# Batch 0's features as whole fp32 products, and the last batch's attention formed turned, in a graph network block on eight cores

### What does this kernel compute?

```python
h = relu(layernorm(x))                                    # x: [32, 256, 256]
x = x + deg * (h @ Wi.T + b) + adj @ (h @ Wj.T)           # first layer
h = relu(layernorm(x))
Wh = einsum('bnf,hfo->bhno', h, W_heads)                  # "features", 4 heads of 256
f1, f2 = (Wh * a1).sum(-1), (Wh * a2).sum(-1)
attn = softmax(where(adj > 0, leaky_relu(f1[:, None] + f2[None, :]), -1e9))
h = concat_heads(elu(attn @ Wh))                          # [N, 1024]
W2h = h @ W_out                                           # "layer2": one more head, called LAST (4)
out = elu(softmax(where(adj > 0, leaky_relu(g1[:, None] + g2[None, :]), -1e9)) @ W2h)
ffn = relu(out @ w1 + b1) @ w2 + b2
x = x + layernorm(ffn + out) * gamma + beta
```

### What does the change do?

Batch 0's features are formed as whole fp32 products of the loaded weights `wv` with a whole `h2t_w`, which shares memory with `ff`; the low part of batch 0's h2t is no longer made, and VectorE writes the logits only after these products. Chunk 0 has its 8 head columns in products of their own. The four matmuls of zeros ahead of the features go. For units 3 and 4 the second attention is formed turned: VectorE makes a diagonal matrix of the inverse sums, a matmul with it turns and normalises the probabilities at once, and the head's output comes out already transposed, so that the transposes of the output, their copies and GpSimd's sum with b2 go; b2 is added by a product of a row of ones, the residual by products with the identity. All banks and the orders of all four engines are new; the diff below shows the beginnings of the orders on TensorE, ScalarE and VectorE and the end of TensorE's.

```diff
@@ -94,6 +94,7 @@
         w2h_s = split("w2h", [P, NT, D])
         z_all = sb("z_all", [P, H + 1, NT * N])
         p_all = sb("p_all", [P, H + 1, NT * N])
+        diag = sb("diag", [P, NT, P])
@@ -112,6 +113,7 @@
         adj_i = p[LAST].bitcast(I32)
         adj_f = ob2
         adj_n = ff
+        h2t_w = ff
         wv = z_all[:, :, :].rearrange("p h n -> p (h n)")[:, 0:DT * WVN].rearrange("p (k n) -> p k n", k=DT)
         wo = hh_all[:, 0:H, :].rearrange("p h (k n) -> p (h k) n", k=DT)
         junk = p_all[:, 0:H, :].rearrange("p h (t n) -> p (h t) n", t=2)
@@ -119,21 +121,21 @@
 
         bank = ctx.enter_context(nc.psum_tensor("bank", [P, 8, 512], F32))
@@ -198,6 +200,12 @@
 
             return i if b == 0 else b + NT - 1
 
+        TURNED_UNITS = range(BATCHES - 1, BATCHES - 1 + NT)
+
+        def diagonal_made(u):
+
+            return TURNED_UNITS[0] + 2 * (u - TURNED_UNITS[0] + 1)
+
         def head_landed(h):
 
             return (heads_in[h], 16) if h < H - 2 else (heads_in[H - 2], 32)
@@ -218,6 +226,7 @@
 
 
         WHOLE_FIRST = 2
+        WHOLE_FEATURES = 1
         WHOLE_OUT = range(BATCHES - 1, BATCHES - 1 + NT)
         WHOLE_UNITS = range(BATCHES - 1, BATCHES - 1 + NT)
@@ -579,6 +586,22 @@
 
             def features(c, b):
 
+                if b < WHOLE_FEATURES:
+                    for h in heads_of_chunk(c):
+                        pe.wait_ge(*head_landed(h))
+                    if c == 0:
+                        pe.wait_ge(columns1_ready, COLUMNS1)
+                    pe.wait_ge(h2t_hi, b + 1)
+                    first = NF if c == 0 else 0
+                    outs = []
+                    for i in range(NT):
+                        lhs = [h2t_w[:, f, i * P:(i + 1) * P] for f in range(DT)]
+                        dst = bank[:, BANK_WH[c][b] + i, :]
+                        if c == 0:
+                            outs.append((dst[:, 0:NF], True, [(lhs[f], wv_columns[:, f, :]) for f in range(DT)]))
+                        outs.append((dst[:, first:CW], c > 0, [(lhs[f], wv[:, f, c * CW + first:(c + 1) * CW]) for f in range(DT)]))
+                    whole_products(outs).then_inc(wh_psum[c], 1)
+                    return
                 for j in sorted({h * WV_CHUNKS // H for h in heads_of_chunk(c)}):
                     pe.wait_ge(wv_lo[j], 1)
                 if c == 0:
@@ -587,7 +610,7 @@
                 outs = [(bank[:, BANK_WH[c][b] + i, 0:CW], True,
                          [(parts(h2t_s, slice(None), f, slice(i * P, (i + 1) * P)),
                            parts(wv_s, slice(None), f, slice(c * CW, (c + 1) * CW))) for f in range(DT)]) for i in range(NT)]
-                products(outs, "lhs", h2t_lo, b + 1).then_inc(wh_psum[c], 1)
+                products(outs, "lhs", h2t_lo, b + 1 - WHOLE_FEATURES).then_inc(wh_psum[c], 1)
 
             def rows_of(k, b):
 
@@ -601,6 +624,14 @@
 
             def turn_p(h, u):
                 pe.wait_ge(p_ready[h] if h == LAST else pn_ready[h], u + 1)
+                if h == LAST and u in TURNED_UNITS:
+                    pe.wait_ge(rinv_ready[h], diagonal_made(u))
+                    _, ts, _, n = unit(u)
+                    for j in range(NT):
+                        last = nc.tensor.matmul(tiles(BANK_PT[h][u])[:, j, n], p[h][:, ts[0], j * P:(j + 1) * P], diag[:, ts[0], :],
+                                                start=(j == 0), stop=(j == NT - 1))
+                    last.then_inc(pt_psum[h], 1)
+                    return
                 turn_over(tiles(BANK_PT[h][u]), p[h], unit_of(h, u)[1]).then_inc(pt_psum[h], 1)
 
             def head_out(h, u):
@@ -611,6 +642,12 @@
                     pe.wait_ge(w2h_hi if whole else done, b + 1)
                 pe.wait_ge(pt_hi[h], u + 1)
                 outs = []
+                if h == LAST and u in TURNED_UNITS:
+                    i = ts[0]
+                    outs = [(tiles(BANK_PV[h][u])[:, i, c * P:(c + 1) * P], c == 0,
+                             [(w2h_w[:, j, c * P:(c + 1) * P], pt_w[:, j, i * P:(i + 1) * P]) for j in range(NT)]) for c in range(DT)]
+                    whole_products(outs).then_inc(pv_psum[h], 1)
+                    return
                 for i in ts:
                     if h == LAST:
                         terms = [(pt_w[:, j, i * P:(i + 1) * P], w2h_w[:, j, :]) if whole else
@@ -652,17 +689,32 @@
                     pe.wait_ge(late_in, LATE_IN)
                 else:
                     pe.wait_ge(ffn_lo, 1)
-                pe.wait_ge(ot_hi, u + 1)
+                if u in TURNED_UNITS:
+                    pe.wait_ge(hh_ready[LAST], u + 1)
+                else:
+                    pe.wait_ge(ot_hi, u + 1)
                 outs = [(tiles(BANK_FF[u])[:, i, n], i == 0,
                          [(w1_f[:, f, i * P:(i + 1) * P], ot_w[:, f, n]) if whole else
                           (parts(w1_s, slice(None), f, slice(i * P, (i + 1) * P)), parts(ot_s, slice(None), f, n))
                           for f in range(DT)]) for i in range(DT)]
                 (whole_products(outs) if whole else products(outs, "rhs", ot_lo, u + 1)).then_inc(f_psum, 1)
 
+            def add_bias(u):
+
+                pe.wait_ge(late_in, LATE_IN)
+                nc.tensor.matmul(tiles(BANK_Y[u])[:, unit(u)[1][0], :], ones_row[:, :], b2_r[0:1, :], start=True, stop=False)
+
             def add_residual(u):
 
                 ts = unit(u)[1]
                 pe.wait_ge(constants, CONST_IDENT)
+                if u in TURNED_UNITS:
+                    i = ts[0]
+                    pe.wait_ge(hh_ready[LAST], u + 1)
+                    for c in range(DT):
+                        nc.tensor.matmul(tiles(BANK_Y[u])[:, i, c * P:(c + 1) * P], ot_w[:, c, i * P:(i + 1) * P], ident[:, :],
+                                         start=False, stop=False)
+                    return
                 pe.wait_ge(ob2_ready, u + 1)
                 for i in ts:
                     nc.tensor.matmul(tiles(BANK_Y[u])[:, i, :], ident[:, :], ob2[:, i, :], start=(i == ts[0]), stop=False)
@@ -684,39 +736,38 @@
 
             warm_up(14, 0)
             turn_adjacency()
+            spread_a(0)
             gathered(0)
             turn_h1(0)
+            pe.wait_ge(degrees, 2)
+            spread_a(1)
             spread_bias()
-            spread_a(0)
             own_products(0)
             neighbour_products(0)
-            spread_a(1)
+            pe.wait_ge(deg_b_ready, 2)
+            gathered(1)
+            pe.wait_ge(x1_ready, 1)
+            turn_h1(1)
             spread_a(2)
-            pe.wait_ge(degrees, 2)
-            turn_h1(1)
-            gathered(1)
+            spread_a(3)
             own_products(1)
-            spread_a(3)
             neighbour_products(1)
-            pe.wait_ge(deg_b_ready, 2)
+            turn_h2(0)
+            pe.wait_ge(columns1_ready, 1)
             gathered(2)
-            turn_h2(0)
-            pe.wait_ge(x1_ready, 1)
+            pe.wait_ge(columns1_ready, 2)
             turn_h1(2)
-            pe.wait_ge(columns1_ready, 1)
-            warm_up(2, 4)
-            warm_up(2, 4)
-            pe.wait_ge(columns1_ready, 3)
             features(2, 0)
+            pe.wait_ge(x1_ready, 2)
+            features(0, 0)
             features(1, 0)
             pe.wait_ge(h1t_lo, 1)
-            features(0, 0)
+            rows_of(0, 0)
+            pe.wait_ge(aht_lo, 1)
             own_products(2)
-            pe.wait_ge(aht_lo, 1)
-            rows_of(0, 0)
             pe.wait_ge(wh_lo[2], 1)
+            rows_of(1, 0)
             turn_h2(1)
-            rows_of(1, 0)
             neighbour_products(2)
             pe.wait_ge(z_ready[0], 1)
             gathered(3)
@@ -725,16 +776,16 @@
             pe.wait_ge(wh_lo[1], 1)
             features(0, 1)
             own_products(3)
+            neighbour_products(3)
             rows_of(0, 1)
-            neighbour_products(3)
+            rows_of(1, 1)
+            pe.wait_ge(x1_ready, 3)
...
@@ -857,18 +904,17 @@
             pe.wait_ge(hh_ready[3], 4)
             add_residual(2)
             pe.wait_ge(hh_ready[2], 4)
+            add_bias(3)
+            pe.wait_ge(y_ready, 2)
             ffn_hidden(2)
-            pe.wait_ge(y_ready, 2)
+            pe.wait_ge(ex_ready[4], 3)
             turn_p(4, 3)
-            pe.wait_ge(ex_ready[4], 3)
+            pe.wait_ge(z_ready[2], 5)
+            add_bias(4)
             turn_p(4, 4)
             head_out(4, 3)
             head_out(4, 4)
             ffn_output(2)
-            pe.wait_ge(f_full, 3)
-            turn_out(3)
-            pe.wait_ge(z_ready[2], 5)
-            turn_out(4)
             ffn_hidden(3)
             ffn_hidden(4)
             add_residual(3)
@@ -977,7 +1023,9 @@
                 for c in range(CHUNKS):
                     act.wait_ge(wh_psum[c], b)
                 act.wait_ge(h2t_psum, b + 1)
-                nc.scalar.activation(h2t_s[0][:, :, :], tiles(BANK_H2T[b]), ACT.Relu).then_inc(h2t_hi, 1)
```

(171 more changed lines are left out.)

175 lines of the change are left out of this document (81 added, 94 removed).

### What does the profiler show before the change?

How to read it: one execution, slowest core, us unless ns; L and a number is a source line. 1 busy time by engine, 2 the same in 40 slices (tenths; PEclk the granted TensorE clock), 3 DMA queues, 4 the chain that set the end, 5 groups by cost and what they waited for, 6 DMA issues and landing times.

```text
span 144.2 us, 3279 instructions; the slowest of 8 cores (143.6 to 144.2 us)
## 1 busy us (share of the span) xinstructions
PE 137.5 (95%) x1004; PEld 128.3 (89%) x1004; DVE 123.7 (86%) x412; ACT 110.7 (77%) x262; POOL 57.1 (40%) x58
## 2 busy tenths in 40 slices
PE   6999899999999999999999999999999999999970
PEld 2478788999999999999999999999999999987850
DVE  1557999899999999998999489899967999859973
ACT  4373898999999999969898996999987780267410
POOL 2303999507377500186704134521290060520512
PEclk9999999999999999999999999999999999999999
DMA  5799995000000000000000000000010000001122
GB/s 97 177 233 283 283 274 80 2 0 0 5 2 0 0 5 0 2 0 0 7 0 0 0 7 0 0 2 5 16 59 0 5 0 0 0 0 33 44 73 75
DMA packets 6723, 6.38 MB, mean 44 GB/s; under 512 B 817, under 2 KB 6578, under 8 KB 6706
## 3 DMA queue, kind: packets, MB, share of 16 engines
q1 hardware_dynamic: 6706, 6.17, 16.4%
HBM read 5.12 MB, written 1.05 MB: 43 GB/s over the span
## 4 chain that ended last, share of the span: by engine, by line
PE 82%; DMA 4%; ACT 3%; SPq 3%; issue 2%; DVE 2%; POOL 1%; POOLq 1%; ACTq 0%
PE bank L472 46%; PE bank L639 16%; PE bank L490 9%; PE bank L481 6%; DMA x_all<-in_x_dram 4%; PE bank L598 3%; PE bank L528 1%; SPq L254 1%; DVE st L1339 1%; ACT p_all L1006 1%; POOL rs L350 1%; ACT hs L946 1%; PE bank L497 1%; SPq L248 1%; POOLq L34 1%
## 5 line engine op out<-in xcount | busy, mean ns | idle before, releaser
L1006 ACT ACTIVATE p_all<-z_all,negm 128x256 f32<-128x256 f32 x40 | 20.0, 506 | 0.2 <-DVE negm L1466 0.2
L995 ACT ACTIVATE z_all<-z_all,f 128x256 f32<-128x256 f32 x40 | 17.9, 508 | 1.1 <-DVE m L1456 0.9
L1456 DVE CUSTOM_DVE_ANT_0 z_all<-bank,mask 128x256 f32<-128x256 f32 x40 | 14.5, 420 | 2.9 <-PE bank L598 1.9
L390 POOL TENSOR_TENSOR p_all<-p_all,rinv 128x512 f32<-128x512 f32 x7 | 7.2, 1041 | 18.4 <-DVE rinv L1482 18.4
L472 PE MATMUL bank<-pt_hi,wh_hi 128*128 128x256 f32 x64 | 13.6, 293 | 0.0
L639 PE MATMUL bank<-wo_hi,ht_hi 128*128 128x258 f32 x64 | 13.3, 289 | 0.0
L1291 DVE TENSOR_TENSOR pt_lo<-bank,pt_hi 128x512 fp32r<-128x512 f32 x17 | 11.5, 685 | 2.0 <-ACT pt_hi L1022 2.0
L1022 ACT ACTIVATE pt_hi<-bank 128x512 fp32r<-128x512 f32 x17 | 9.9, 593 | 4.1 <-PE bank L490 4.1
L639 PE MATMUL bank<-wo_lo,ht_hi 128*128 128x258 f32 x64 | 12.9, 283 | 0.0
L472 PE MATMUL bank<-pt_hi,wh_lo 128*128 128x256 f32 x64 | 12.7, 279 | 0.0
L1040 ACT ACTIVATE p_all<-bank,minus_one 128x512 f32<-128x512 f32 x16 | 10.9, 685 | 1.8 <-PE bank L472 1.7
(11 more groups left out here) (177 smaller groups left out, 409.8 us busy)
## 6 DMA issues: line engine op xcount, KB each, us to landing
z_all<-in_L_gnn_W_heads_dram SPq DMA_DIRECT2D x4, 256.0 KB, 7.9
hh_all<-in_L_gnn_W_out_dram SPq DMA_DIRECT2D x1, 1024.0 KB, 8.7
x_all<-in_x_dram SPq DMA_DIRECT2D x3, 256.0 KB, 7.6
out_dram<-x_all SPq DMA_DIRECT2D x3, 256.0 KB, 2.9
wij<-in_L_gnn_W_t_dram SPq DMA_DIRECT2D x2, 256.0 KB, 4.6
w_f<-in_L_gnn_w_dram SPq DMA_DIRECT2D x2, 256.0 KB, 6.4
x_all<-in_x_dram SPq DMA_DIRECT2D x2, 128.0 KB, 2.9
p_all<-in_adj_t_dram SPq DMA_DIRECT2D x2, 128.0 KB, 3.3
```

The lines of the kernel that those rows point to most:

```text
L995: nc.scalar.activation(z[h][:, i, :], z[h][:, i, :], ACT.Prelu, bias=f1, alpha=SLOPE).then_inc(leaky_ready[h], 1)
L1006: last = nc.scalar.activation(p[h][:, i, :], z[h][:, i, :], ACT.Exp, bias=m, accum_out=rsum[h][:, b, i, :])
L1456: last = nc.vector.tensor_tensor_reduce(z[h][:, i, :], tiles(BANK_ROWS[k][b])[:, h % 2, :], mask[:, i, :], 1.0, -3e38, ALU.add, ALU.max, m ...
```

### What were the times without the change?

| | |
|---|---|
| time, median of 3 | 146.38 us (146.2 to 146.58) |
| the profiled execution: time, span | 146.05 us, 144.2 us |
| spans of the eight cores | 143.6 to 144.2 us |
| granted TensorE clock of the cores | 0.993 to 1.0 of full speed |
| TensorE matmul busy | 137.5 us, 95% of the span |
| TensorE weight load busy | 128.3 us, 89% |
| VectorE busy | 123.7 us, 86% |
| ScalarE busy | 110.7 us, 77% |
| GpSimd busy | 57.1 us, 40% |
| DMA | 6.38 MB; mostly in the first 24 us |

### Faster or slower?

Slower: a run takes 0.72% more time than it did.

The changed kernel took 147.52 us, median of 6 runs (147.29 to 147.59), the kernel before beside it on the same chip 146.44 us (146.2 to 146.7). The ratio is 1.0072, 95% interval [1.0059, 1.0085]: slower by 1.1 us.

The account below looks back on a forecast made before the run. The prediction took TensorE to bound the kernel almost everywhere, with the chain behind it counting only in the tail. Start +0.4 and tail -0.8 gave -0.4 us from 146.4: 146.0 us, 8 in 10 between 144.7 and 147.3.

Parts of the forecast that it names:

- the first: Whole kernel: TensorE bounds it almost everywhere from 15.5 us to the last batch's attention, longest wait 0.6 us.
- The features' price: Start, batch 0: whole fp32 products instead of split ones, with narrow head columns, cost TensorE 1.85 us more.
- the sum for the start: Start: dearer feature products, less removed filler matmuls and a filled wait, lose about 0.4 us of TensorE's time.
- The fillers and the 0.6 us wait: Start: four removed filler matmuls give back 0.86 us; gathering batch 1 before its turn fills TensorE's 0.6 us wait.
- The low parts that need no longer be waited for: Start, batch 0, on GpSimd and VectorE: gain nothing by themselves, since TensorE had other work.
- The tail: Last chain: turned attention drops output transposes, ScalarE eviction and the wait before the hidden layer; 0.7 to 0.8 us less.
- The products that add b2: Last batch's attention on TensorE: these bias products lie in gaps; no cost of their own was counted.
- The other side: New orders bring TensorE stalls of a few tenths each, narrow products cost full weight loads: 147.2 us; slower, chance 0.31.

### Why was the prediction wrong?

**Main cause.** The forecast was 146.0 us, faster by 0.4; measured were 147.52 against 146.44. The step that failed is the first, from which the sum was taken: that TensorE bounds the kernel almost everywhere, so that the start can be counted in TensorE's own time. VectorE had no term. Up to batch 0's masked logits at 36 us the time hangs on VectorE. This was so even before the change: on every core TensorE's weight load for batch 1's first feature chunk waited 0.25 to 0.29 us for VectorE. The changed kernel gets to the logits 0.82 us later (36.44 against 35.62 us, mean of eight cores); what follows to the start of batch 1's second feature chunk (44.30 instead of 42.56 us) takes another 0.48 us longer, the transposes of one head taken off, which now stand ahead of it. With twelve of VectorE's reductions ahead of the logits cut to a quarter of their columns, the changed kernel took 146.63 us (1.0016 of before, instead of 1.0072): some 0.8 of the 1.1 us. With a quarter of the feature products left out, so that TensorE's part was as short as before, it took 147.50 us: nothing.

What made VectorE late: the change had moved VectorE's mask of the adjacency, which had run at 9.11 us while VectorE was about to wait for batch 1's x, behind the first residual, and one affine operation (0.41 us) from ScalarE to VectorE; on five cores it also brought two collisions with GpSimd of 0.4 to 1.05 us each, and on a sixth VectorE waited 1.63 us for a copy of ScalarE. On the two cores without either, the second chunk starts 20.2 us after the features, on the six others 21.04 to 21.48 us; the spans are 143.6 and 144.4 us against 145.2 to 145.8. That comparison puts 0.8 to 1.3 us on the collisions and that wait, on the cores that set the time. How the 0.82 us divides among the moved operations and the holds was not isolated, and no run took the collisions away: moving GpSimd's calls only moved them (147.50 and 147.31 us).

**The features' price** was right in kind and a little small: 5.73 us became 7.80, +2.07 instead of +1.85 (the narrow products of the head columns took 0.09 us an instruction, some 0.7 us together, where 0.6 was counted). That it would come off the time one for one was wrong both ways. In the changed kernel it cost nothing where VectorE was late, as the shortened products show. On the old orders, features whole and everything else as before, it cost 3.35 us (149.75 against 146.4), since the head sums came late to VectorE and two of its reductions then ran into GpSimd, 1.50 us instead of 0.42 each. As a count of TensorE's time the sum for the start was nearly right: on the two undisturbed cores TensorE works without a gap, and by their distance the start would lose 0.58 us in the mean, where 0.4 was forecast. (An estimate: the features start 0.98 us earlier, the second chunk 2.00 us later after them, and 0.44 of that are the transposes.)

**The fillers and the 0.6 us wait** were to give 1.46 us back. The wait was counted as the longest of the part from 15.5 us on, but that is where it ends. On the old orders the fillers gave nothing: the features started at 24.37 us instead of 24.34. On the new ones the features did start 0.98 us earlier, and VectorE was not ready for what they brought.

**The low parts that need no longer be waited for** were to gain nothing, since TensorE had other work. That rested on the same false step. VectorE's saved low part (0.69 us) does lie in the stretch that counts; it was spent on the mask and the affine operation.

**The tail** was to bring 0.7 to 0.8 us and lost 0.29 (13.14 us from the end of layer 2 to the last product, before 12.85). The chain was right in its parts: the diagonal took 0.29 us, each head's product stayed at 1.95 us, the hidden layer started without a wait. With the old form put back into the changed kernel the tail took 13.34 us and the kernel 147.97 us, so the turned form gains, by 0.20 us of the tail. Two terms failed. The products that add b2 were said to lie in gaps; without them the tail takes 12.64 us, so they cost 0.50, and the turned form without them is 0.70 shorter than the old one in the same orders, as was forecast. And the new orders, which had no term, cost 0.49 us there with the old form in place: ScalarE copies layer 2's output (0.58 us) between the probabilities and the first turned copy, and TensorE then waits 0.35 us for that copy. Where the rest arises stays open, and no run moved this call.

**The other side** was named as stalls of a few tenths and 147.2 us, with a chance of 0.31. The sign and nearly the size came so, a little beyond the range's 147.3; the place (behind the features) and the engine (VectorE) were not seen.

### What carries over to other kernels?

An engine that shows no idle time may still be led by another: here TensorE was busy 13.97 of 14 us in the stretch before the change, and its weight load still waited 0.27 us for VectorE. Look at the waits of the weight loads too. Then compare the distances between moments of two engines over all cores: where one distance is constant to some hundredths and the other varies by a microsecond, as after the change, the constant one is the dependence; where both are constant, as before it, they do not tell. A shortened run of each engine's work does. Before an operation moves to VectorE or up in its order, look for what it displaces from an idle gap, and for the GpSimd instructions that will run beside it.

### What did the runs show of the hardware?

A VectorE addition, cast or two-input reduction in SBUF that starts just behind a GpSimd subtraction or sum of 128x512 is held until about its end: an addition of 128x2 of 0.17 us became 1.22, a cast of 128x16 took 1.23 instead of 0.20, a reduction with both inputs in SBUF 1.50 instead of 0.42; the same kind of reduction with an input in PSUM stayed at 0.42. Which of two engines is first varies from core to core within one run, and with it a core's span: by 0.9 us between two cores of the changed kernel that start the features within 0.07 us. The 14 matmuls of zeros at the start took from 4.71 to 6.02 us on the eight cores of one run. Before the change the core with the longest was not the last at the features; after it the features start latest (23.74 to 23.78 us) on the three cores whose zeros ended latest (7.14 to 7.20 us).
